# One block from attention to the recurrence, with fills, an earlier set-up and a power for the second root

### Which function is being tuned?

```python
def _L0_tok_ref(x, W, b, gamma, beta):      # x: (32, 500, 64)
    y = relu(conv of 5 taps, 64 -> 128 channels)          # (32, 496, 128)
    mean, var = y.mean((0, 1)), y.var((0, 1))             # over all 32 sequences
    return (y - mean) * rsqrt(var + EPS) * gamma + beta
def _L0_attn_ref(x, ...):                   # 8 heads of 16
    q, k, v = (gelu(x @ W.T + b) for W, b in ...)
    o = softmax(q @ k.T / 4) @ v
    return gelu(o @ Wo.T + bo)
def _L0_ffn_ref(x, ...):                    # recurrence of 496 steps
    def step(carry, x_t):
        logits = concat([h, c, x_t]) @ W_sel.T + b_sel
        onehot = one_hot(argmax(logits), 4)               # one of 4 modules
        g = gates of the chosen module from x_t and h
        return lstm_activate(g, c)
h = _L0_tok_ref(x, ...)
h = h + _L0_attn_ref(_layernorm(h), ...)
h = h + _L0_ffn_ref(_layernorm(h), ...)
```

### What does the change do?

The second norm and the recurrence become functions that are called at the end of attention's block, engine by engine, so two barriers go. Their tiles are views of attention's tiles and PSUM banks. The output projections of sequences 0 and 1 are issued in attention's last half, that of 2 behind it. The second root becomes an addition on VectorE and a power of -0.5 on GpSimd; two preloads of activation tables in the second norm and one ahead of the recurrence go. The convolution's block ends with 24 fills, the first norm begins with 2 in place of 6, and the recurrence's 16 fills go. The set-up of the recurrence's weights begins two sequences earlier. The first piece of x (two sequences) is loaded one sequence at a time, ahead of the small tile `tokv`. The copy of `place` moves to GpSimd in the first block.

```diff
-SET_UP_FROM = B_ALL - 14
+SET_UP_FROM = B_ALL - 16
...
+        power = sb("power", [CH, NCH])
...
                 sp.dma_start(tokw[:, :, :], tok_w).then_inc(s_tok, 16)
+                for j in range(2):
+                    at = j * T_IN
+                    sp.dma_start(X[0:D, at:at + T_IN], x[:, at:at + T_IN]).then_inc(s_x0[j], 16)
+                    sp.dma_start(X[D:2 * D, at:at + T_IN], x[:, at + 1:at + T_IN + 1]).then_inc(s_x0[j], 16)
                 sp.dma_start(tokv[:, :], tok_v).then_inc(s_tok, 16)
-                for i in range(PIECES):
+                for i in range(1, PIECES):
...
                     for i in range(2):
+                        if n == 0:
+                            pe.wait_ge(s_x0[i], 32)
...
+                pe.wait_ge(s_z, 1)
+                for _ in range(END_FILL):
+                    nc.tensor.matmul(fill0[:, :], busy[:, 0:C], busy[:, :], start=True, stop=True)
...
+                nc.gpsimd.memset(power[:, :], -0.5).then_inc(s_z, 1)
...
+                nc.gpsimd.tensor_copy(place[:, :], const(K_PLACE)[0:BROWS, :]).then_inc(s_pl, 1)
...
+            gb = [qs[0][0], qs[0][1], qs[1][0], qs[1][1]]
+            cen2, wide2, fill2 = bank[0:4], bank[4:6], bank[6]
...
+            def project_out(n):
+                if n < 2:
+                    nc.tensor.wait_ge(s_max, ALL_SCORES - 1 + n)
+                else:
+                    nc.tensor.wait_ge(s_exp, ALL_EXPS - 3 + n)
+                nc.tensor.wait_ge(s_fc, 2 * n + 2)
+                nc.tensor.matmul(cen2[n][:, 0:T], aw[:, 3, :], XH[:, n, :], start=True, stop=True).then_inc(s_wo, 1)
+
+            def second_norm_pe(pe):
...
+                keep_clock(512)
+                project_out(3)
+                keep_clock(512)
+                centred(0)
+                centred(1)
+                variance(0)
+                centred(2)
+                variance(1)
+                centred(3)
+                spread(0)
+                keep_clock(512)
+                variance(2)
+                spread(1)
+                keep_clock(512)
+                variance(3)
+                keep_clock(512)
+                spread(2)
+                keep_clock(512)
+                keep_clock(512)
+                spread(3)
+                for _ in range(10):
+                    keep_clock(512)
+
+            def second_norm_act(act):
+                nc.scalar.preload_act_table(ACT.Gelu)
...
+                for n in range(B):
+                    gelu_o(n)
+                squared(0)
+                squared(1)
+                squared(2)
+                to_sbuf(0)
+                squared(3)
+                to_sbuf(1)
+                to_sbuf(2)
+                to_sbuf(3)
...
+                def guarded(n):
+
+                    dve.wait_ge(s_var2, n + 1)
+                    nc.vector.tensor_scalar(sd2[:, n, 0, :], wide2[n % 2][0:CH, T:T + NCH], EPS, None, ALU.add).then_inc(s_sd2, 1)
...
+            def second_norm_pool(pool):
+                for n in range(B):
+
+                    pool.wait_ge(s_sd2, n + 1)
+                    nc.gpsimd.tensor_tensor(sd2[:, n, 1, :], sd2[:, n, 0, :], power[:, :], ALU.pow).then_inc(s_rs2, 1)
...
+            ob = [rest[0][0][:, SPAN * B * i:SPAN * B * (i + 1)].rearrange("p (t b) -> p t b", b=B) for i in range(2)]
+            xr = [rest[1][1][:, (WIN + 2) * i:(WIN + 2) * (i + 1)] for i in range(2)]
+            tig, tf, to = rest[0][1][:, 0:2 * HF], rest[0][1][:, 4 * HF:5 * HF], rest[0][1][:, 2 * HF:4 * HF]
+            uu, vv, c2 = (rest[1][0][:, HF * i:HF * (i + 1)] for i in range(3))
...
+                pool.wait_ge(s_xz, B)
...
-                for _ in range(ENTRY_FILL):
-                    keep_clock(512)
+                pe.wait_ge(s_xz, B)
                 nc.tensor.matmul(cr[:, 0:HF], busy[:, 0:C], busy[:, 0:HF], start=True, stop=True)
                 pe.wait_ge(s_xr, 1)
...
-                for _ in range(6):
+                for _ in range(2):
                     keep_clock(pr[0], 512)
                 centred(0)
...
                         if k == 2 and g + 1 < ROUNDS:
                             max_rows(g + 1)
+                        if g == ROUNDS - 1 and k in (0, 2):
+                            project_out(k // 2)
...
                 turn_back(ROUNDS // 4 - 2)
+                project_out(2)
                 turn(ROUNDS // 2 - 1, ROUNDS // 4 - 1)
                 turn_back(ROUNDS // 4 - 1)
+
+                second_norm_pe(pe)
+                lstm_pe(pe)
```

More of the change, by code:

```diff
@@ L164, in set_up_lstm, with seq_slots @@
                     nc.vector.tensor_copy(bp[64:BROWS, :], br[64:BROWS, :]).then_inc(s_bz, 1)
+        place = sb("place", [BROWS, C], bf16)
+        power = sb("power", [CH, NCH])
+        def seq_slots(tile, t, n):
+            return tile[:, ROW * t + 1:ROW * (t + n) + 1].rearrange("p (t b z) -> p t b z", b=B, z=2)[:, :, :, 0]
         attn_scope = stack.enter_context(ExitStack())
@@ L181, in audio_tower @@
             cps = [ps(f"conv{i}", on=p) for i in range(4)]
+            fill0 = ps("fill0", on=p)
+            END_FILL = 24
             s_tok, s_par, s_eps = sem("conv_weights_loaded"), sem("params_loaded"), sem("eps_set")
             s_x = [sem(f"x_loaded{i}") for i in range(PIECES)]
+            s_x0 = [sem(f"x_loaded_first{i}") for i in range(2)]
             s_conv, s_relu, s_st = sem("conv_ready"), sem("relu_ready"), sem("stats_ready")
@@ L816, in _ @@
                 centred(3)
-                keep_clock(512)
-                keep_clock(512)
                 spread(0)
                 keep_clock(512)
+                variance(2)
                 spread(1)
-                variance(2)
                 keep_clock(512)
@@ L1176, in _, with lstm_dve @@
                                          chosen_c(t).rearrange("p (b z) -> p b z", z=1).broadcast_to([C, B, 2]), ACT.Copy).then_inc(s_cc, 1)
-            @block.vector
-            def _(dve):
-                nc.vector.tensor_copy(place[:, :], const(K_PLACE)[0:BROWS, :]).then_inc(s_pl, 1)
-                dve.wait_ge(s_z, 4 + GROUP)
+            def lstm_dve(dve):
+                dve.wait_ge(s_z, 5 + GROUP)
                 for t in range(T):
@@ L1210, in _, with of_half, width, stack_q @@
                                                    ).then_inc(s_h if t + 1 < T else s_last, 1)
+            block = p.enter_context(nc.Block())
+            HALVES = 8
+            ROUNDS = B * HALVES
+            LAG = 2
+            def of_half(g):
+                n, h = divmod(g, HALVES)
+                return n, h // 4, h % 4
+            def width(cp):
+                return PART[2 * cp] + PART[2 * cp + 1]
+            @block.sync
+            def _(sp):
+                def stack_q(n, part):
+                    for a, (qp, kp) in enumerate(PAIRS):
+                        if qp == part:
+                            sp.dma_start(qk[n][a * HD:(a + 1) * HD, :, :], parts[0][n][:, part, :]).then_inc(s_ld[n], 16)
+                def stack_k(n, part):
+                    for a, (qp, kp) in enumerate(PAIRS):
+                        if kp == part:
+                            sp.dma_start(kk[n][a * HD:(a + 1) * HD, :, :], parts[1][n][:, part, :]).then_inc(s_ld[n], 16)
+                for n in range(B):
+                    sp.wait_ge(s_split, 4 * n + 1)
+                    stack_q(n, 0)
+                    sp.wait_ge(s_kc, 2 * n + 1)
+                    stack_k(n, 0)
+                    sp.wait_ge(s_split, 4 * n + 4)
+                    stack_q(n, 1)
+                    stack_q(n, 2)
+                    sp.wait_ge(s_kc, 2 * n + 2)
+                    stack_k(n, 1)
+                    sp.wait_ge(s_kr, 2 * n + 2)
+                    stack_k(n, 2)
+                store_sequences(sp)
@@ new lines, in _, with squared, deviation, to_sbuf @@
+            @block.scalar
+            def _(act):
+                def squared(n):
+                    act.wait_ge(s_cen, n + 1)
+                    if n >= 2:
+                        act.wait_ge(s_var, n - 1)
+                    nc.scalar.activation(sq[n % 2][:, :], cen[n][:, 0:T], ACT.Square).then_inc(s_sq, 1)
+                def deviation(n):
+                    act.wait_ge(s_var, n + 1)
+                    nc.scalar.activation(sd[:, n, 0, :], wide[n % 2][0:CH, T:T + NCH], ACT.Sqrt, bias=eps[0:CH, 0:1]).then_inc(s_sd, 1)
+                def to_sbuf(n):
+                    act.wait_ge(s_spr, n + 1)
+                    if n >= 2:
+                        act.wait_ge(s_xh, n - 1)
+                    nc.scalar.activation(rb[n % 2][:, :], wide[n % 2][:, 0:T], ACT.Copy).then_inc(s_rb, 1)
+                def gelu(n, j):
+                    act.wait_ge(s_pr, 3 * n + j + 1)
+                    if n >= 2:
+                        act.wait_ge((s_split, s_kr)[j], (4 * (n - 1), 2 * (n - 1))[j])
+                    nc.scalar.activation(qs[j][n % 2][:, :], pr[(3 * n + j) % 2][:, 0:T], ACT.Gelu, bias=ab[:, j:j + 1]).then_inc(s_ge, 1)
+                def gelu_v(n):
```

(157 more changed lines are left out.)

622 lines of the change are left out of this document (184 added, 438 removed).

### What did one profiled run look like?

How to read it: one execution, slowest core, us unless ns; L and a number is a source line. 1 busy time by engine, 2 the same in 40 slices (tenths; PEclk the granted TensorE clock), 3 DMA queues, 4 the chain that set the end, 5 groups by cost and what they waited for, 6 DMA issues and landing times.

```text
span 1435.4 us, 100190 instructions; the slowest of 8 cores (1430.2 to 1435.4 us)
## 1 busy us (share of the span) xinstructions
PE 1379.7 (96%) x45648; PEld 1123.4 (78%) x45651; DVE 631.0 (44%) x2804; ACT 703.5 (49%) x3738; POOL 122.0 (9%) x470
## 2 busy tenths in 40 slices
PE   7977798899999999999999999999999999999999
PEld 3344676578888888888888888888888888888887
DVE  1447577334444444444444444444444444444444
ACT  2235587634444444444444444444444444444444
POOL 5003122000000000000000000000000000000000
PEclk9998799999999999999999999999999999999999
DMA  9209400000000000000000000000000000000000
GB/s 226 91 1 121 53 4 4 2 4 1 2 0 2 0 2 0 2 0 3 0 2 0 2 0 2 0 2 0 2 0 2 0 2 0 2 0 2 0 2 1
DMA packets 13281, 19.60 MB, mean 14 GB/s; under 512 B 2284, under 2 KB 10620, under 8 KB 12924
## 3 DMA queue, kind: packets, MB, share of 16 engines
q1 hardware_dynamic: 13180, 18.46, 7.0%
HBM read 11.34 MB, written 1.02 MB: 9 GB/s over the span
## 4 chain that ended last, share of the span: by engine, by line
PE 79%; issue 1%; DVE 0%; ACT 0%; POOL 0%; POOLq 0%; DVEq 0%
PE g_ig L1037 15%; PE g_lf L1037 12%; PE g_lf L1060 8%; PE cr L1070 8%; PE g_o L1044 7%; PE g_o L1065 7%; PE g_lf L1055 6%; PE g_lf L1050 5%; PE g_ig L1002 4%; PE g_lf L1002 2%; PE g_o L1009 2%; PE g_o L995 1%; PE g_ig L995 1%; PE fill L990 0%; PE g_lf L995 0%
## 5 line engine op out<-in xcount | busy, mean ns | idle before, releaser
L1037 PE MATMUL g_ig<-wh,hs 128*16 128x128 f32 (+3 forms) x7920 | 309.0, 273 | 0.2 <-issue 0.2
L1190 DVE TENSOR_SCALAR sel<-kc,behind 128x8 f32<-128x8 f32 x495 | 114.4, 231 | 423.0 <-ACT over L1162 423.0
L1162 ACT ACTIVATE over<-g_lf 128x4 f32<-128x4 f32 x495 | 86.2, 174 | 347.4 <-PE g_lf L1037 347.4
L1037 PE MATMUL g_lf<-wh,hs 128*16 128x68 f32 (+3 forms) x7920 | 215.2, 226 | 0.0
L1044 PE MATMUL g_o<-wh,hs 128*16 128x128 f32 (+3 forms) x3960 | 199.6, 273 | 0.0
L1037 PEld LDWEIGHTS g_ig<-wh,hs 128*16 128x16 f32 (+3 forms) x7920 | 197.6, 100 | 1.0 <-issue 0.8
L1173 ACT ACTIVATE tc<-g_lf 128x4 f32<-128x4 f32 x496 | 86.1, 174 | 208.8 <-PE g_lf L1055 208.8
L1060 PEld LDWEIGHTS g_lf<-sel,vv 128*64 128x64 f32 x1980 | 105.3, 134 | 79.2 <-DVE sel L1190 28.3
L1209 DVE SCALAR_TENSOR_TENSOR hs<-g_o,tc 128x4 f32<-128x4 f32 x496 | 80.7, 163 | 171.9 <-ACT tc L1173 169.5
L1166 ACT ACTIVATE tig<-g_ig 128x128 f32<-128x128 f32 x496 | 137.8, 278 | 36.5 <-PE fill L1091 6.0
L1070 PE MATMUL cr<-c,sel 128*24 128x64 f32 (+3 forms) x3960 | 152.8, 226 | 0.0
(11 more groups left out here) (158 smaller groups left out, 2003.3 us busy)
## 6 DMA issues: line engine op xcount, KB each, us to landing
X<-x_dram SPq DMA_DIRECT2D x31, 250.0 KB, 10.6
q_stack<-parts SPq DMA_DIRECT2D x24, 124.0 KB, 12.6
k_stack<-parts SPq DMA_DIRECT2D x24, 124.0 KB, 13.8
wx<-w_ih_dram SPq DMA_DIRECT2D x1, 1040.0 KB
wh<-w_hh_dram SPq DMA_DIRECT2D x1, 1040.0 KB
out_dram<-ob SPq DMA_DIRECT2D x15, 64.0 KB, 1.5
kc<-consts_dram SPq DMA_DIRECT2D x1, 282.0 KB, 17.1
aw<-attn_w_dram SPq DMA_DIRECT2D x1, 256.0 KB, 16.9
```

The lines of the kernel that those rows point to most:

```text
L1037: made.append(nc.tensor.matmul(bank[32 * s:32 * s + m, 0:n], hs[:, at:at + m], wh[:, s, half, cols], start=False, stop=True, skip_group_ch ...
L1190: nc.vector.tensor_scalar(sel[tt][:, ROW * nxt:ROW * (nxt + 1)], const(K_PICK)[:, ROW * tt:ROW * (tt + 1)], behind[:, 0:1], 0.5, ALU.is_gt ...
```

### How long did it take before?

| what | value |
|---|---|
| median of 3 runs | 1436.96 us |
| profiled execution, its own time | 1437.21 us |
| its span on the slowest core | 1435.4 us |
| spans of the 8 cores | 1430.2 to 1435.4 us |
| TensorE matmuls busy | 1379.7 us (96%) |
| TensorE weight loads busy | 1123.4 us (78%) |
| VectorE busy | 631.0 us (44%) |
| ScalarE busy | 703.5 us (49%) |
| GpSimd busy | 122.0 us (9%) |
| mean granted clock of TensorE, the slowest core | 0.986 |
| granted clock from 85 to 105 us | 0.83 |
| granted clock from 105 to 290 us | 0.91 |
| granted clock from 290 us on | 1.00 |

### What happened to the run time?

Run time went down by 0.6%.

The kernel after took 1428.16 us (median of 5 runs, 1426.9 to 1430.21) against 1436.96 us: a ratio of 0.994, 95% interval 0.9924 to 0.9955, so 8.8 us less. The forecast was 1425.2 us. Its profiled execution took 1426.9 us, with a span of 1425.1 us on the slowest core (again core 4), and spans of 1421.9 to 1425.1 us on the eight cores. Stage times are single profiled executions, and the experiments ran on three chips: on one of them, that of the first four experiments, the convolution took 76.8 to 77.5 us in place of 75.3.

A forecast was written before the change was run, and what follows sets the result against it. TensorE, busy 96% of the span, was taken as the bound, with gains only at two seams: 1436.96 - 3.9 (first) - 7.9 (second, 9.2 less a 1.3 us table load) = 1425.2 us, range 1421 to 1431.

The forecast's parts named there:

- First seam: Convolution to first norm: fills at the fast rate bridge the gap, first variance at 91.6 in place of 95.48; gain 3.9 us.
- Two projections in attention's last half: End of attention: two early output projections delay the exponentials by about 1.3 us, so the last store ends near 266.9.
- From attention's last store, one projection (0.9 us) and a second norm of 12.9 us to the last xz: Attention to second norm: one projection, then the norm without its two table loads, gives xz at 280.8 in place of 284.28.
- A table load of 1.3 us moves into the first step: Recurrence's first step: the tanh table is loaded there, giving about 1.3 us back.
- Entry: Second norm to recurrence: fills held TensorE until 290.20; after the change gates start near 281.1 in place of 290.3.
- The recurrence's code is only moved: Recurrence, about 1145 us of TensorE's time: its code is only moved, so it is charged nothing.
- First sequences singly: Start of the kernel: loading them singly gains about 0, since TensorE still waits for the small vector tile, now queued behind.

The follow-up runs named there:

- the first four experiments: Kernel after with front fills put back (1429.88 us), two projections behind the last exponential (1432.51), second root on ScalarE (ratio 0.9952); kernel before without entry fills (1433.46).

### Why was the prediction right on the whole, and 3 us too hopeful?

The forecast was 1425.2 us, 11.8 us less; measured were 1428.16 us, 8.8 us less, inside the range of 1421 to 1431. On the mean core it was 8.4 us. The main cause of the gain is that time was taken off the seams ahead of the recurrence: 3.65 us between the convolution and the first norm, 4.14 us between attention and the second norm, and 4.39 us at the entry of the recurrence, all means of 8 cores from the two traces. About 4 us were given back: 2.07 in attention's last half, 0.45 in the second norm and 1.45 in the recurrence.

The barriers that the merged block removed were themselves a small part. In the old kernel the first output projection began 0.33 us behind attention's last store, and what followed was four projections of 5.26 us in all, most of it at a granted clock of 0.50. Without its 16 fills, but with its barrier, the old kernel went from the last xz to the gates in 0.96 us, the merged one in 0.87. The 4.14 us between attention and the second norm, the second largest gain, were not taken apart by a run: that they come from three projections issued earlier and the fourth at full clock is read from the two traces alone.

- **First seam: 24 fills keep TensorE at full clock, the vector chain is shorter, 3.9 us.** Right in size, with 3.65 us. With the old fills put back the seam lost 1.67 us, so this much is the clock's. The chain of VectorE ended 1.55 us sooner behind the convolution; measured at the seam the rest is 1.98 us, or 1.06 against a run of the old front on the same chip. With the old fills the granted clock was 0.50 behind an idle stretch of 4.86 us and a fill came every 0.43 us, at full clock it takes 0.21 to 0.24 us. The Trainium skill ("TensorE: Matmul & The Clock Gate", Part 1) has TensorE at two clocks, 1.2 and 2.4 GHz, and says that idling drops it to the lower; the trace agrees. With the front part alone in the old kernel the seam fell by 3.66 us, so it acts by itself.
- **Two projections in attention's last half delay the exponentials by about 1.3 us.** The right mechanism, mis-sized: 2.07 us. The exponentials waited 0.72, 0.29 and 0.99 us for TensorE. With both projections moved out, the 2.07 us came back and 1.38 us were lost in the next stage.
- **From attention's last store, one projection (0.9 us) and a second norm of 12.9 us to the last xz.** This term was too small. From attention's last store to the last xz the cores took 15.04 us (18.73 before), 1.1 us more than the 13.9 forecast. The forecast took two table loads off the norm and put nothing in for GpSimd's power, which takes 1.01 to 1.02 us for 4 columns. The power still is the better choice here: with the root back on ScalarE the norm took 14.49 us, not 13.77. The clock had a part as well: on five cores it fell to 0.50 near the norm's end, and the norm took 13.9 to 14.1 us there but 13.44 on the three others.
- **A table load of 1.3 us moves into the first step.** Wrong. No load stands ahead of the first tanh, and the first gates to the end of step 1 took 2.77 us before and after. After the load for Gelu no other came, so what it brought served tanh as well. This error, to the other side, hid 1.3 us of the rest; in so far the total came near by luck.
- **Entry: 16 fills hold TensorE 5.9 us behind the last xz, and without them the gates follow at once.** Right for core 4, where this stage fell from 6.1 to 0.41 us. But the path from the last xz to the gates took 6.1 us on four cores before, core 4 among them, and 4.4 us on the other four, where the fills ran at full clock. After the change it took 0.41 us on the three cores at full clock, and 0.97 to 1.26 on the five others, where the ten fills at the norm's end (3.21 us on core 0, 2.32 on core 4) held up the gates. The mean gain of the stage was 4.39 us, not core 4's 5.7. Taking the row of one core for the kernel was the error. The old kernel without these fills was 5.5 us faster (ratio 0.9962, 0.9952 to 0.9972), so this part needs no merged block. Five of its eight cores then run at half clock around the entry, and its first eight steps take 1.2 us longer; stages account for 3.1 of the 5.5 us.
- **The recurrence's code is only moved, so it is charged nothing.** This is the largest miss to the hopeful side. From step 8 to step 495 it took 1120.79 us against 1119.34: 0.83 us of it in steps 9 to 16, where TensorE stood 1.05 to 1.61 us at one instruction on all 8 cores and 1.12 to 1.40 us at a second on four, and 0.62 us in the 479 steps behind, which may be scatter. With two wide fills fewer and 16 small ones more ahead of the recurrence, 14 instructions more in all, the waits of over 1 us vanished and the stretch took 1118.5 us (four cores). With the 16 wide entry fills back it took 1118.30 us (six cores), so that putting them back cost 3.2 us at the entry and only 0.6 us at the end. Each of the 12 long waits began within 0.35 us of the landing of a 16 KB packet of instructions, and no such packet came in the 479 steps behind step 16. The Trainium skill ("Runtime: NRT & Kernel Launch", Instruction fetch mechanics) says that the sequencer fetches its stream in blocks and that crossing into the next is mostly hidden. The trace shows such blocks, but the time at the crossings was not hidden here. That the waits belong to the fetch, and not to the work around them, is a close inference: they go with the packets and with the number of instructions ahead, and no record names what released TensorE.
- **First sequences singly: about 0.** Right. The first matmul came at 7.63 us against 7.54, and what it waited for was the small vector tile queued behind the four loads.

Added up for the mean core, the forecast was too hopeful by 0.25 us at the first seam, 0.7 in attention's last half, 1.15 in the norm, 1.3 at the entry and 1.45 in the recurrence. The table load gave 1.3 us back. That leaves about 3.5 us, the distance between the 11.8 us of the forecast and the 8.4 of the mean core. Two small slips in the forecast's working change nothing: five fills in 2.34 us are 0.47 us each (0.43 is from one start to the next), and 0.9 and 12.9 us behind 266.9 give 280.7, not 280.8.

What stays open: why TensorE stands still for over 1 us behind some packets and not behind others; the 0.62 us of the later steps; and attention, which differed by over 1 us between kernels with the same code there.

### What carries over to other kernels?

Read a seam on every core before a gain is taken from it: the stage with the 16 entry fills took 4.4 us on four cores and 6.1 on the others, and the row that was read came from one of the latter. A fill is worth its time only where the clock that it keeps saves more than it costs; 4.3 us at the entry bought 1.2 us in the first steps. Work put into another engine's gap should be held against the engine that sets the pace, here three waits of ScalarE that together made 2 us. Fills kept only for the clock need a look on every core too: ten of them held up the entry on the five cores whose clock had fallen all the same. And code that is only moved can still cost 0.1% of the time, most of it in the first pass of its loop.

### What did the runs show of the hardware?

- A change in the number of TensorE instructions ahead of the loop moved or removed waits of 1.05 to 1.61 us in its first pass, the same on nearly all cores; the recurrence differed with it by 1.5 to 2.5 us, of which 0.8 to 2.2 us lay in steps 9 to 16.
- 38 packets of instructions, 16 KB each, came on queue 8 up to 34 to 38 us behind step 1, and none on this queue for the rest of the loop. All 37 waits of over 1 us in three kernels began within 0.42 us of the landing of one.
- A power of 124x4 elements on GpSimd took 1.01 us, where the tensor_tensor of 128x4 in attention took 0.20 us.
- Tanh ran behind Gelu with no table load between; before, with its preloads, there were three loads of 1.28 us more.
- Behind the idle stretch at the entry, with the recurrence's small matmuls following at once, five of eight cores fell to a granted clock of 0.50 and three stayed at 1.00. Core 4 was at 0.55 and 0.50 in the two stretches of 4 us from 284 to 292 us, though TensorE was busy all the time. With the 16 wide fills four cores fell, and all were back at full clock when the steps began. This is core 4 of the kernel before, with the fills:

```profile
286.00:288.00 2.00, 2.00 (x7) 0.75 (x6) 0.00 (x0) 0.00 (x0) 0.00 (x0) 0.61 0.04 8
288.00:290.00 2.00, 2.00 (x6) 0.73 (x5) 0.00 (x0) 0.00 (x0) 0.00 (x0) 0.54 0.00 0
290.00:292.00 2.00, 2.00 (x72) 1.44 (x70) 0.00 (x0) 0.19 (x2) 0.00 (x0) 1.00 0.00 0
```
